# Expert layers: the normalisation joins the experts' program, with the first expert's products between its groups of transposes

**Trace summary.** How to read it: one execution, slowest core, us unless ns; L and a number is a source line. 1 busy time by engine, 2 the same in 40 slices (tenths; PEclk the granted TensorE clock), 3 DMA queues, 4 the chain that set the end, 5 groups by cost and what they waited for, 6 DMA issues and landing times. The chain is left out here.

```text
span 1586.7 us, 26298 instructions
## 1 busy us (share of the span) xinstructions
PE 1468.9 (93%) x8162; PEld 1171.3 (74%) x8162; DVE 1321.6 (83%) x2170; ACT 1026.7 (65%) x1764; POOL 551.2 (35%) x508
## 2 busy tenths in 40 slices
PE   5699999959999669999999999999999999689897
PEld 4366566537878548888888888888888888567786
DVE  7877777558888749999999999999999999778796
ACT  5256556635555358878778887778887787355453
POOL 4211212130454234443355433454434540113442
PEclk9899999979999779999999999999999999889999
DMA  4500010020530395334443344443444531204600
GB/s 132 177 21 21 21 31 11 1 100 17 118 80 1 110 284 120 81 79 106 106 106 87 85 102 96 106 101 85 92 105 93 114 84 40 90 10 96 111 9 27
DMA packets 88769, 129.22 MB, mean 81 GB/s; under 512 B 9088, under 2 KB 63488, under 8 KB 88704
## 3 DMA queue, kind: packets, MB, share of 16 engines
q1 hardware_dynamic: 88224, 126.82, 33.2%
q0 software_dynamic: 480, 1.57, 0.5%
HBM read 46.40 MB, written 15.86 MB: 39 GB/s over the span
## 5 line engine op out<-in xcount | busy, mean ns | idle before, releaser
L253 ACT ACTIVATE ab_PTh<-PS 128x512 fp32r<-128x512 f32 x512 | 278.8, 598 | 150.0 <-PE PS L207 148.4
L259 DVE TENSOR_TENSOR ab_PTl<-PS,ab_PTh 128x512 fp32r<-128x512 f32 x512 | 329.1, 684 | 42.7 <-ACT ab_PTh L253 38.3
L233 DVE TENSOR_REDUCE ab_nmax<-PS 128x1 f32<-128x1024 f32 x256 | 310.9, 1215 | 10.1 <-PE PS L195 10.1
L239 ACT ACTIVATE ab_probs<-PS,ab_nmax 128x1024 f32<-128x1024 f32 x256 | 288.2, 1126 | 0.0
L207 PE MATMUL PS<-ident,ab_probs 128*128 128x128 f32 x2048 | 265.9, 273 | 0.5 <-DVE ab_PTl L259 0.3
L207 PEld LDWEIGHTS PS<-ident,ab_probs 128*128 128x128 f32 x2048 | 237.4, 140 | 27.7 <-issue 1.5
L193 PE MATMUL PS<-ab_K,ab_QS 128*128 128x512 f32 x512 | 223.9, 437 | 9.2 <-PEq L1251 7.0
L712 DVE TENSOR_REDUCE pa_NMP<-PS 128x4 f32<-128x512 f32 x288 | 179.1, 683 | 57.1 <-PE PS L592 56.2
L195 PE MATMUL PS<-ab_K,ab_QS 128*128 128x512 f32 x512 | 202.4, 395 | 0.0
L224 PE MATMUL PS<-ab_PTl,ab_V 128*128 128x512 f32 x512 | 201.4, 393 | 0.0
L683 ACT ACTIVATE ca_PT<-PS 128x1024 f32<-128x1024 f32 (+1 forms) x192 | 149.1, 810 | 80.8 <-PE PS L623 78.7
(11 more groups left out here) (210 smaller groups left out, 2601.6 us busy)
## 6 DMA issues: line engine op xcount, KB each, us to landing
e_cw<-cw SPq DMA_DIRECT2D x16, 1024.0 KB, 25.1
ab_K<-ab_rh SPq DMA_DIRECT2D x62, 256.0 KB, 4.3
ab_K<-ab_T SPq DMA_DIRECT2D x62, 256.0 KB, 5.1
ab_T<-ab_raw SPq DMA_DIRECT2D x120, 128.0 KB, 2.3
ab_VS<-v_b SPq DMA_DIRECT2D x16, 512.0 KB, 5.5
ab_QS<-ab_rh SPq DMA_DIRECT2D x31, 256.0 KB, 3.0
ab_QS<-ab_T SPq DMA_DIRECT2D x31, 256.0 KB, 3.7
e_W<-in_f_w SPq DMA_DIRECT2D x20, 384.0 KB, 6.2
```

The lines of the kernel that those rows point to most:

```text
L233: nc.vector.tensor_reduce(nmax[:, k % 4:k % 4 + 1], src, AX.X, ALU.max, negate=True).then_inc(A.max_ready, 1)
L239: nc.scalar.activation(prob[k % 2][:, 0:w], flat(bank(k))[:, 0:w], ACT.Exp, bias=nmax[:, k % 4:k % 4 + 1], scale=1.0, **kw).then_inc(A.p_r ...
L253: nc.scalar.activation(part(k, PTh, a, b), src(m, a, b), ACT.Copy).then_inc(A.ph_ready, 1)
L259: nc.vector.tensor_tensor(part(k, PTl, a, b), src(m, a, b), part(k, PTh, a, b), ALU.subtract).then_inc(A.pl_ready, 1)
```

**Timings so far.**

| what | value |
|---|---|
| time, median of 3 runs | 1593.27 us (1592.76 to 1595.1) |
| the profiled execution: its time, its span | 1588.43 us, 1586.7 us |
| PE busy over the span | 1468.9 us (93%) |
| DVE busy | 1321.6 us (83%) |
| ACT busy | 1026.7 us (65%) |
| POOL busy | 551.2 us (35%) |
| first expert layer, first instruction of its normalisation | at 334.88 us |
| second expert layer, the same | at 1376.12 us |

**Computes.**

```python
x = x + attn_a(_layernorm(x))
x = x + ffn(_layernorm(x))
x = x + attn_b(_layernorm(x))
x = x + ffn(_layernorm(x))

def _layernorm(x, axis=-1, eps=1e-05):
    m = jnp.mean(x, axis=axis, keepdims=True)
    v = jnp.var(x, axis=axis, keepdims=True)
    return (x - m) / jnp.sqrt(v + eps)

def ffn(x, router_w, expert_bias, w1, w3, w2, sw1, sw3, sw2):   # 2 shared experts, 8 routed, the best 2 taken
    def _ffn(x, w1, w2, w3):
        return jax.nn.silu(x @ w1.T) * (x @ w3.T) @ w2.T
    shared = sum of _ffn(xf, sw1[i], sw2[i], sw3[i]) over 2 shared experts
    rw, sel = jax.lax.top_k(xf @ router_w.T + expert_bias, 2)
    combine = softmax(rw) placed at sel, 0 elsewhere
    return shared + sum over e of combine[:, e] * _ffn(xf, w1[e], w2[e], w3[e])
```

**Patch.** The normalisation is no longer a block of its own. A new helper, `normaliser`, gives its pieces, and each engine's program in the experts' block calls them at chosen places. On TensorE the order becomes: transposes of groups 0 and 1, `up(0)`, transposes of group 2, `up(1)`, transposes of group 3, the router. The transposes use banks 4 to 7 of PSUM instead of 0 to 3. On ScalarE the high part of group 3 comes after the first silu; on VectorE the low part of group 3 comes after the first gate. GpSimd's split of expert 1's weights now waits for all four low parts. The first eight `up` wait for the low part of their own tokens. Two semaphores become one.

```diff
+def normaliser(nc, tag, c, X, xh, xl, ident, PS, b0):
+
+
+    class L: pass
+    L = L()
+    sb = lambda n, s, d: c.enter_context(nc.sbuf_tensor(f"{tag}_{n}", s, d))
+    sem = lambda n: c.enter_context(nc.semaphore(f"{tag}_{n}"))
+    nrm = sb("nrm", [P, NT, E], f32)
+    bn = sb("bn", [P, NT, 6], f32)
+    st = sb("st", [P, 7, NT], f32)
+    stats, var_ready, root_ready, norm_ready, tr_ready, hi_ready, lo_ready = (
+        sem(n) for n in ("stats", "var_ready", "root_ready", "norm_ready", "tr_ready", "hi_ready", "lo_ready"))
+    L.lo_ready = lo_ready
+    dif, mean, var, root, half, rstd, t = (st[:, i, :] for i in range(7))
+
+    def statistics(dve):
+        ch = Chain(dve, stats)
+        tt, ts = nc.vector.tensor_tensor, nc.vector.tensor_scalar
+        for a in range(NT):
+            ch.step(nc.vector.bn_stats(bn[:, a, :], X[:, a, :]))
+        ch.wait()
+        me, ve, mo, vo = (bn[:, :, i] for i in (1, 2, 4, 5))
+        ch.step(tt(mean, me, mo, ALU.add))
+        ch.step(tt(dif, me, mo, ALU.subtract))
+        ch.then(tt(var, ve, vo, ALU.add))
+        ch.then(tt(t, dif, dif, ALU.mult))
+        ch.step(ts(mean, mean, 0.5, None, ALU.mult))
+        ch.step(ts(t, t, 0.25, EPS, ALU.mult, ALU.add))
+        ch.then(ts(var, var, 1.0 / E, None, ALU.mult))
+        tt(var, var, t, ALU.add).then_inc(var_ready, 1)
+        dve.wait_ge(root_ready, 1)
+        ch.then(nc.vector.reciprocal(rstd, root))
+        ch.then(tt(t, rstd, rstd, ALU.mult))
+        ch.then(tt(half, t, var, ALU.mult))
+        ch.then(ts(t, half, -0.5, 1.5, ALU.mult, ALU.add))
+        ch.then(tt(half, t, rstd, ALU.mult))
+
+    def normal(dve, g):
+        for a in range(4 * g, 4 * g + 4):
+            nc.vector.tensor_scalar(nrm[:, a, :], X[:, a, :], mean[:, a:a + 1], half[:, a:a + 1],
+                                    ALU.subtract, ALU.mult).then_inc(norm_ready, 1)
+
+    def low(dve, g):
+        dve.wait_ge(hi_ready, g + 1)
+        nc.vector.tensor_tensor(xl[:, g * C:(g + 1) * C], PS[:, b0 + g, :], xh[:, g * C:(g + 1) * C],
+                                ALU.subtract).then_inc(lo_ready, 1)
+
+    def root_of(act):
+        act.wait_ge(var_ready, 1)
+        nc.scalar.activation(root, var, ACT.Sqrt).then_inc(root_ready, 1)
+
+    def high(act, g):
+        act.wait_ge(tr_ready, g + 1)
+        nc.scalar.activation(xh[:, g * C:(g + 1) * C], PS[:, b0 + g, :], ACT.Copy).then_inc(hi_ready, 1)
+
+    def transposes(pe, g):
+        for a in range(4):
+            pe.wait_ge(norm_ready, 4 * g + a + 1)
+            ins = nc.tensor.transpose(PS[:, b0 + g, a * P:(a + 1) * P], nrm[:, g * 4 + a, :], ident[:, :])
+        ins.then_inc(tr_ready, 1)
+
+    L.statistics, L.normal, L.low, L.root_of, L.high, L.transposes = statistics, normal, low, root_of, high, transposes
+    return L
 
 
 def attention_core(nc, tag, c, PS, ident, causal, DQK):
@@ -788,9 +853,8 @@
         v = sb("v", [P, 8, NT], f32)
         m1, m2, dif, e, den, w1, w2, top = (v[:, i, :] for i in range(8))
         cT = sb("cT", [P, P], f32)
-        r_ld, r_split, logits, low_logits, routed, exp_ready, cmb_tr, cT_ready, cw_st = (
-            sem(n) for n in ("r_ld", "r_split", "logits", "low_logits", "routed", "exp_ready", "cmb_tr", "cT_ready",
-                             "cw_st"))
+        r_ld_cw_st, r_split, logits, low_logits, routed, exp_ready, cmb_tr, cT_ready = (
+            sem(n) for n in ("r_ld_cw_st", "r_split", "logits", "low_logits", "routed", "exp_ready", "cmb_tr", "cT_ready"))
         wide = lambda a: a.unsqueeze(2).broadcast_to([P, NT, NE])
         rows = lambda a: a.unsqueeze(1).broadcast_to([P, NT, NE])
         DIF, CMB = 12, 18
@@ -805,42 +869,36 @@
             pool.wait_ge(w_hi, i + 1)
             nc.gpsimd.tensor_tensor(wl[j][:, :], W[:, i, :], wh[j][:, :], ALU.subtract).then_inc(w_ready, 1)
 
-        def prepare(block):
-            @block.sync
-            def _(sp):
-                sp.dma_start(W[:, 0, :], d["f_w"][0]).then_inc(w_ld[0], 16)
-                sp.dma_start(rw[:, :], d["router"]).then_inc(r_ld, 16)
-                sp.dma_start(bias[:, :], d["ebias"].broadcast_to([P, NE])).then_inc(r_ld, 16)
-                sp.dma_start(rank[:, :], d["rank"].broadcast_to([P, NE])).then_inc(r_ld, 16)
-                for i in range(1, NX):
-                    sp.dma_start(W[:, i, :], d["f_w"][i]).then_inc(w_ld[min(i, 2)], 16)
-
-            @block.gpsimd
-            def _(pool):
-                split(pool, 0)
-                pool.wait_ge(r_ld, 48)
-                nc.gpsimd.memset(words(rwz[:, :, :]), 0.0).then_inc(r_split, 1)
-                pool.wait_ge(r_split, 1)
-                rw4 = rw[:, :].unsqueeze(1).broadcast_to([P, 4, NE])
-                nc.gpsimd.tensor_copy(rwh, rw4).then_inc(r_split, 1)
-                pool.wait_ge(r_split, 2)
-                nc.gpsimd.tensor_tensor(rwl, rw4, rwh, ALU.subtract).then_inc(r_split, 1)
-                split(pool, 1)
-
-        layernorm_transposed(nc, f"{tag}_ln", X, xh, xl, ident, PS, prepare)
+        L = normaliser(nc, f"{tag}_ln", c, X, xh, xl, ident, PS, 4)
         block = c.enter_context(nc.Block())
 
         @block.sync
         def _(sp):
+            sp.dma_start(W[:, 0, :], d["f_w"][0]).then_inc(w_ld[0], 16)
+            sp.dma_start(rw[:, :], d["router"]).then_inc(r_ld_cw_st, 16)
+            sp.dma_start(bias[:, :], d["ebias"].broadcast_to([P, NE])).then_inc(r_ld_cw_st, 16)
+            sp.dma_start(rank[:, :], d["rank"].broadcast_to([P, NE])).then_inc(r_ld_cw_st, 16)
+            for i in range(1, NX):
+                sp.dma_start(W[:, i, :], d["f_w"][i]).then_inc(w_ld[min(i, 2)], 16)
             sp.wait_ge(cT_ready, 1)
-            sp.dma_start(cw_dram.rearrange("t e p -> (t e) p"), cT[:, :]).then_inc(cw_st, 16)
-            sp.wait_ge(cw_st, 16)
+            sp.dma_start(cw_dram.rearrange("t e p -> (t e) p"), cT[:, :]).then_inc(r_ld_cw_st, 16)
+            sp.wait_ge(r_ld_cw_st, 64)
             for i in range(NE):
                 sp.dma_start(cw[:, i, :].rearrange("p (t q) -> p t q", q=P),
                              cw_dram[:, i, :].unsqueeze(0).broadcast_to([P, NT, P])).then_inc(cw_ld[cw_part(i)], 16)
 
         @block.gpsimd
         def _(pool):
+            split(pool, 0)
+            pool.wait_ge(r_ld_cw_st, 48)
+            nc.gpsimd.memset(words(rwz[:, :, :]), 0.0).then_inc(r_split, 1)
+            pool.wait_ge(r_split, 1)
+            rw4 = rw[:, :].unsqueeze(1).broadcast_to([P, 4, NE])
+            nc.gpsimd.tensor_copy(rwh, rw4).then_inc(r_split, 1)
+            pool.wait_ge(r_split, 2)
+            nc.gpsimd.tensor_tensor(rwl, rw4, rwh, ALU.subtract).then_inc(r_split, 1)
+            pool.wait_ge(L.lo_ready, 4)
+            split(pool, 1)
             split(pool, 2)
             split(pool, 3)
             for n in range(4 * SH, NQ):
@@ -859,6 +917,8 @@
                 x, t, hh = w // 8, (w // 2) % 4, w % 2
                 if w % 8 == 0:
                     pe.wait_ge(w_ready, x + 1)
+                if w < 8 and hh == 0:
+                    pe.wait_ge(L.lo_ready, t + 1)
                 if w >= 2:
                     pe.wait_ge(g_ready, w - 1)
                 if w == TURN:
@@ -889,9 +949,14 @@
                     ins = nc.tensor.matmul(PS[:, 4 + n % 2, :], high, Gh[s][:, :], start=False, stop=hh == 1)
                 ins.then_inc(y_done, 1)
 
+            L.transposes(pe, 0)
+            L.transposes(pe, 1)
             up(0)
+            L.transposes(pe, 2)
             up(1)
+            L.transposes(pe, 3)
             pe.wait_ge(r_split, 3)
+            pe.wait_ge(L.lo_ready, 4)
             for t in range(4):
                 for x in (xl, xh):
                     ins = nc.tensor.matmul(PS[:, 6, :], flat(rwz[:, :, :])[:, t * P:(t + 1) * P], x[:, t * C:(t + 1) * C],
@@ -923,11 +988,16 @@
                     act.wait_ge(y_done, (w - GBUF) // 2 + 1)
                 nc.scalar.activation(Gh[w % GBUF][:, :], G[w % GBUF][:, :], ACT.Copy).then_inc(gh_ready, 1)
 
+            L.root_of(act)
+            for g in range(3):
+                L.high(act, g)
             for w in range(NW):
                 act.wait_ge(h_ready, w + 1)
                 if w >= 4:
                     act.wait_ge(g_ready, w - 3)
                 nc.scalar.activation(sl[w % 4][:, :], PS[:, w % 2, :], ACT.Silu).then_inc(silu_ready, 1)
+                if w == 0:
+                    L.high(act, 3)
                 if w > 0:
                     high(w - 1)
                 if w == 6:
@@ -1015,7 +1085,13 @@
                 dve.wait_ge(gh_ready, w + 1)
                 tt(Gl[w % GBUF][:, :], G[w % GBUF][:, :], Gh[w % GBUF][:, :], ALU.subtract).then_inc(gl_ready, 1)
 
+            L.statistics(dve)
+            for g in range(4):
+                L.normal(dve, g)
+                if g > 0:
+                    L.low(dve, g - 1)
             gate(0)
+            L.low(dve, 3)
             dve.wait_ge(logits, 1)
```

**Forecast.** The prediction took TensorE's wait for the normalisation chain as the bound. First layer 1.9 + 0.3 - 0.7, second 2.1 + 0.3 + 1.0 - 0.7, together 4.2 us off 1593.3: 1589.1 us, range 1585.5 to 1592.8.

**Outcome.** The edit hardly moved the run time (-0.44%).

The changed kernel takes 1585.99 us (median of 5 runs, 1584.32 to 1589.16) against 1593.41 us before (5 runs, 1592.76 to 1595.1). The ratio is 0.9956, 95% interval 0.9945 to 0.9967: 7.0 us less, 5.3 to 8.8. Faster, and by two thirds more than the 4.2 us that were forecast. The time lies inside the range given, near its lower end.

The account below looks back on a forecast made before the run.

Parts of the forecast that it names:

- From there TensorE has work without gaps, so the layers end earlier by as much as TensorE gets ahead: Both expert layers, after normalisation: TensorE works without gaps, so its gain shortens the layers, together 4.2 us.
- The split of expert 1's weights in VectorE's way: Normalisation in both expert layers: GpSimd's subtraction no longer holds VectorE up, giving 1.9 and 2.1 us with smaller delays.
- The rest of the restructuring: Head of each expert layer: the router moves forward far less than the products, 0.3 us a layer beside the split's gain.
- The products between the transposes: Head of each expert layer: two product groups run early but delay the last transposes; router gain 0.3 us a layer.
- The clock: Early in the second expert layer: denser work lets the clock rise sooner, which may give 1 us more.
- The price behind: Both layers, while VectorE gates and routes: two splits run beside it; subtractions may lose 1.5 us, half felt by TensorE.
- The forecast way to a slower kernel: Both layers: low-clock products delay transposes, splits hinder VectorE, TensorE waits 3 us more than it gains; 1597 us, slower chance 0.06.

**Why the prediction was right in direction and too small.**

The change makes the kernel 7.0 us faster (ratio 0.9956, 0.9945 to 0.9967); 4.2 were forecast, and the time, 1585.99 us, lies just inside the range given, 1585.5 to 1592.8. The main cause: in the middle of each expert layer VectorE waits for broadcasts of the combining weights, and these start when the router is done. The change brings the store of the router's result, which starts them, forward by 2.0 and 3.2 us in the two layers. With that store held back by 3.0 us a layer, and nothing else altered, the time rose from 0.9956 to 0.9989 of the time before: 5.3 of the 7.0 us were lost, though TensorE ran ahead as far as before at the layer's head. And with the wait undone, by letting VectorE wait for each of these broadcasts alone instead of for three together, the changed kernel went from 0.9956 to 0.9888, 10.8 us less, so this wait did hold the layers up.

What comes behind the wait hardly varies: from its end to the start of VectorE's last multiplication with combining weights it took 89.8 us in the first layer, in five of the six kernels below (91.2 in the one with the split put back), and 90.9 to 92.0 in the second.

Over the kernels that have this wait, the time goes with the store's place. "The split" is GpSimd's split of expert 1's weights into high and low parts, which the change moves behind the normalisation. The store is counted from the layer's first instruction, in one profiled execution each:

| kernel | store, layer 1 and 2 (us) | earlier, sum (us) | saved by the ratio (us) |
|---|---|---|---|
| before | 51.51, 53.13 | | |
| only the split moved | 50.38, 50.86 | 3.4 | 3.8 |
| changed, split put back | 50.59, 50.49 | 3.6 | 4.8 |
| changed | 49.49, 49.89 | 5.3 | 7.0 |
| changed, transposes all ahead of the products | 48.31, 47.96 | 8.4 | 8.4 |
| changed, store held back | 52.46, 52.92 | -0.7 | 1.8 |

The time saved exceeds the store's shift by up to 2.5 us (1.7 in the changed kernel). That is of the size of the intervals' half-widths (1.4 to 2.1 us) and of the differences between single executions; how much of it is TensorE's lead, no run tells.

Point by point:

- "From there TensorE has work without gaps, so the layers end earlier by as much as TensorE gets ahead" failed. TensorE stood idle in the middle of both layers, as the windows of the trace before had it (0.50 us busy of 4 at 1484, second layer), and the page's chain of waits had a broadcast of 1% of the span on it. The first product starts 6.4 and 6.7 us earlier and the router's products 3.0 and 3.9; with all of that kept and only the store held back, 5.3 of the 7.0 us were lost. The prediction read only the first 20 us of a layer. That its sum came near is in part luck: it added up what brings the router forward (1.5 and 2.7 us; the store came 2.0 and 3.2 us earlier), in order to know how far TensorE gets ahead, and the same pieces bring the broadcasts forward, which is what counts.
- The split of expert 1's weights in VectorE's way, forecast at 1.9 and 2.1 us: right. The first normalisation starts 1.7 us earlier in the first layer, and the eight take 1.55 us less in the second. Alone the move took the kernel to 0.9976, 3.8 us less, with the router's logits 1.2 and 2.3 us earlier. Taken out of the changed kernel again, it cost 2.2 us, with overlapping intervals. The Trainium skill, "SBUF — State Buffer", section "SBUF: two separate sides", says that VectorE and GpSimd share a pair of ports which, for some kinds of VectorE instruction, one of the two holds to its end while the other fully blocks. The trace agrees: a 128x16 operation that takes 0.17 us took 1.66 beside a subtraction of 1.82 us, and ended (344.43) with it (344.40).
- The rest of the restructuring, forecast at 0.3 us a layer, is the term that was mis-sized. Joining the two blocks, with the split already moved and without products between the transposes, saved a further 4.6 us (from 0.9976 to 0.9947); the router's logits came 2.0 and 2.9 us earlier. Without the meeting of all engines and the wait for all four low parts, the first product runs right behind the last transposes, 13.9 us after the layer's start instead of 15.9 and 16.4, and the router's follow sooner.
- The products between the transposes, thought to be worth a little, bring nothing that the times show. They hold back the last transposes, and so the fourth low part, from 15.6 to 18.7 us after the layer's start. Without them the kernel measured 0.9947 against 0.9956; the intervals overlap, so a loss is not shown.
- The clock: right that it rises sooner. The first product shorter than those at the low level (0.50 of full speed, 1.2 GHz) stands 20.3 and 23.6 us after the start of the two layers before, 14.6 and 16.8 after. Of the 1 us forecast for it no run gives the share: without products between the transposes that product came at 17.5 and 17.0 us, and the router was no later.
- The price behind, the two splits beside VectorE's gate and routing, forecast as 1.5 us lost of which half is felt, 0.7 us a layer: right in size, by another way. One subtraction of VectorE lost 0.86 and 0.83 us (1.55 and 1.52 us instead of 0.69), and all of it reached the store.
- The forecast way to a slower kernel (1597 us), TensorE waiting 3 us more a layer than it gains, did not come: it waited 2.20 and 1.50 us for the fourth low part, ahead of the router's products, less than its lead of 6.4 and 6.7, and the lost 0.9 us is one operation's, once.

What stays open: why the wait of each layer differs by up to 3 us between executions. From the store to the end of the wait in the middle it took 52.0 to 55.0 us in the first layer and 55.8 to 58.9 in the second, over the six kernels of the table (2 us of the 55.0 are a later start of the broadcasts behind the store); the profiled execution of the changed kernel drew 58.9 where that of before drew 56.9.

**What to carry to other kernels.**

Before a lead at the head of a stage is counted at its end, look through the whole stage for a wait that ends on something else, here a DMA, and ask what starts that: then cost the change by the path to that start. Work that needs all groups (the router) gained nothing here from putting work that needs one (the first products) in front of it. And a semaphore shared by several transfers makes the first user wait for the last of them: here three experts' broadcasts waited for one by one, instead of together, were worth 10.8 us, more than the change itself.

**What the runs showed of the hardware.**

- The eight broadcasts of 1 MB in each layer took a median of 25.1 us (26.3 after) from issue to landing, and the five that the wait needs were in 50 to 57 us after the first was issued. By division that is 10 to 11 us each, an estimate, where the compute that uses one expert's weights takes some 16 (also an estimate: four turns of 18 products, which start 0.23 us apart). Where each was waited for alone, VectorE did not wait for them in the middle of the layer any more.
- Which transfers a semaphore stands for shows nowhere in the rows: VectorE's wait for them is told as "issue" or as TensorE's. The Trainium skill, "DMA: Bandwidth & Descriptors", section "Why a DMA increments its semaphore by 16 and not by 1", says that when two transfers in flight share one semaphore, a wait for the count of the first can pass before the first has fully landed. That is why the group of three has to be waited for whole; no run here waited for a part of a group. What the runs show is the price: the wait went when the group did.
- An idle stretch can cost more than its length. In the second layer TensorE stood for 5.4 us before the change and 7.7 after; its granted clock fell to 0.50 of full speed (1.2 GHz), and its products were still 0.43 us apart instead of 0.23 when it resumed, for 4.4 us (10 products, from 1487.50) and 5.7 us (13, from 1487.37). That is some 2.2 and 2.8 us more than at full clock. In the first layer, where TensorE stood for 1.4 and 2.4 us, and in the second without the wait, the clock stayed at 1.00.
